# Gathering node rows during the mean passes and keeping them in DRAM for the destination stage: a two-layer graph kernel on one core

## The chip, the cores and the metric

The kernel runs on one core of one Trainium2 chip. The metric is the device time of one execution in microseconds, the median over the runs. The engines are PE (matrix), DVE (vector), ACT (scalar), POOL (GpSimd, which issues all indirect DMAs here) and SP (SyncE, which issues all plain DMAs).

## The reference, cut to what matters

There are 50,000 nodes with 128 features each (`x`) and 25,000 edges from `src` to `dst`. The first layer is a three-step graph convolution with a residual and a layer norm; the second is an attention over edges with another residual and layer norm.

```python
def _sage_conv(x, src, dst, Wl, bl, Wr):
    msg = x[src]
    summed = jax.ops.segment_sum(msg, dst, num_segments=N_NODES)
    cnt = jax.ops.segment_sum(jnp.ones((src.shape[0],), x.dtype), dst, num_segments=N_NODES)
    mean = summed / jnp.maximum(cnt, 1.0)[:, None]
    return mean @ Wl.T + bl + x @ Wr.T
h = jax.nn.relu(_sage_conv(x, src, dst, Wl0, bl0, Wr0))
h = jax.nn.relu(_sage_conv(h, src, dst, Wl1, bl1, Wr1))
x = _layernorm(x + _sage_conv(h, src, dst, Wl2, bl2, Wr2))
# attention layer: per edge, attn = (q[src] * (k[dst] + ek)) summed per head, mixed by W_exp,
# softmax over the edges of one src, times (v[dst] + ev), summed into src
x = _layernorm(x + (v_nodes - agg) @ W_out)
```

A node without incoming edges has a mean of zero, so that most nodes need only the dense part of the first layer; the nodes that are a `dst` need the means as well.

## The kernel before, in words

The edges are sorted on the core by `dst` first. Sorted edges are then worked through in NC = 49 chunks of CH = 512 edges, a chunk being TPC = 4 tiles of 128 rows; nodes in NN = 98 chunks of 512 rows. The stages follow each other:

- `mean0`: for each chunk POOL gathers four tiles of `x[src]` into the slot `c % 8` of the buffer `GX` (U = 8 slots); PE turns them, DVE sums segments with a scan (`mean_seg`, L1371), PE multiplies by the weights (`mean_prod`), DVE scales (`mean_scale`, L1378), and SP stores the product to `prod_table[0]` in sorted order (`prod_store`). PE also looks up, for each edge, where the mean of its source stands (`lookup`).
- `mean1` and `mean2` (the second and third mean pass): the same with rows gathered from `prod_table[0]` and `prod_table[1]` by `lookup`; the dense layer chain of 49 node chunks runs between the chunks of each pass on PE, ACT and DVE (`chain_t`, `chain_1`, `chain_2`, `chain_y`, `add_x`, `norm`), with SP loading x (`x_load`) and storing normed rows (`x_store`).
- `dst`: for each chunk of 512 sorted edges POOL gathers the rows `x[dst]` into `GX` (`dst_gather`, seven chunks ahead), SP loads the three products (`pl_load`), PE, ACT and DVE run the layer chain with them, and POOL scatters the normed rows to `x_prime` (`put`, L712); `settle` waits for the scatter and gives the slot of `normed` free. PE also makes another look-up per chunk here.
- `attend`: POOL gathers three times four tiles per chunk (edge features, `x_prime[src]`, `x_prime[dst]`); the dense part of the second layer for all nodes runs between the chunks.
- `rest`: POOL scatters the attended rows to the output.

Every engine has its own program, in which `run(eng, phase, stages, count)` (L111) writes out a software pipeline: each stage has a lead in chunks, and step s calls each stage for the chunk s + lead, in the order of the list. Steps outside a whole number of eights are written out; the others stand in a hardware loop of eight chunks per turn (`Fori`). A `Signal` is a semaphore (or one for each buffer, for DMAs) with the counts to wait for; `after(c)` is the count once chunk c is done, `after(c, U)` the same for eight chunks earlier, which is how a slot is known to be free. `hold` is a semaphore increment that only keeps a second wait apart from the first.

An indirect DMA takes its 128 row numbers from one column of an index tile. Inside a hardware loop POOL copies the columns of four chunks at a time from `col_i` or `lookup` into a small tile at a fixed place (`stage`, L643, BLOCK = 4) before they are used. `mean_stage` asks for the slot of the last chunk of its block (`end`) to be free, and `mean_gather` for the slot of its own chunk:

```python
pool.wait_ge(m_turned.of(end), m_turned.after(end, U))   # mean_stage
pool.wait_ge(m_turned.of(c), m_turned.after(c, U))       # mean_gather
```

Before `mean1` and `mean2` POOL waits until all products of the pass before are stored, and before `dst` until all rows of `mean2` are turned.

Of the kernel before, what the change touches and what calls it, by code (L numbers as in the profile page):

```python
# [11 lines left out]
P = 128  # L12
TPC = 4
CH = P * TPC
U = 8
BLOCK = 4
# [5 lines left out]
ZEROS = 256  # L22
DENSE = 5
# [124 lines left out]
def gnn_kernel(nc, x, src, dst, ea, Wl0, bl0, Wr0, Wl1, bl1, Wr1, Wl2, bl2, Wr2,  # L148
# [27 lines left out]
    with ExitStack() as ctx:  # L176
        def sb(name, shape, dt=F32):
            return ctx.enter_context(nc.sbuf_tensor(name, shape, dt))

        def sem(name):  # L180
            return ctx.enter_context(nc.semaphore(name))
# [82 lines left out]
        idx_a = sb("idx_a", [P, U, TPC], I32)  # L264
        idx_b = sb("idx_b", [P, U, TPC], I32)
        idx_c = sb("idx_c", [P, U, TPC], I32)
        idx_d = sb("idx_d", [P, U, TPC], I32)
# [55 lines left out]
        held = {e: sem(f"held_{e}") for e in ("sp", "pool", "dve")}  # L323
# [41 lines left out]
        MEANS = [(f"mean{i}", NC) for i in range(3)]  # L365
        CHAIN = [("dense", NN), ("dst", NC)]
# [4 lines left out]
        POOLED = [*MEANS, ("dst", NC)]  # L371
        idx_ready = signal("idx_ready", U, 1, POOLED + ATT)
        put_ready = signal("put_ready", U, 1, DST + REST)
        gathered = signal("gathered", U, 64, MEANS + DST + ATT, 0)
# [8 lines left out]
        pl_in = signal("pl_in", U, 48, DST)  # L383
# [10 lines left out]
        x_out = signal("x_out", 4, 16, NODES)  # L394
# [5 lines left out]
        ea_got = signal("ea_got", U, 64, ATT, 0)  # L400
# [21 lines left out]
        EDGE = 2  # L422

# [59 lines left out]
        def _(sp):  # L483
# [75 lines left out]
            run(sp, "mean1", [(6, flag_load), (DENSE + 8, first(x_load)), (1, prod_store), (DENSE, first(x_store))], NC)  # L559
            run(sp, "mean2", [(6, flag_load), (DENSE + 8, second(x_load)), (1, prod_store), (DENSE, second(x_store))], NC)  # L560
# [11 lines left out]
            run(sp, "dst", [(11, low_load), (4, pl_load)], NC)  # L572
# [50 lines left out]
        def _(pool):  # L623
# [19 lines left out]
            def stage(c, signal_, *copies):  # L643


                first, count = c.slot(U), BLOCK if not isinstance(c.j, int) else min(BLOCK, NC - c.index())
                for to, cols in copies:
                    last = pool.tensor_copy(to[:, first:first + BLOCK, :].rearrange("p c t -> p (c t)"),
                                            take_cols(cols, c.index() * TPC, BLOCK * TPC))
                last.then_inc(signal_.of(c), count)  # L650

            def block_of(f):

                return lambda c: f(c) if c.u % BLOCK == 0 else None

            def gather(buf, table, idx, c, sig):
                for t in range(TPC):
                    pool.indirect_dma_start(buf[:, c.slot(U), t, :], None, table,  # L658
                                            bass.IndirectOffsetOnAxis(ap=idx[:, c.slot(U), t:t + 1], axis=0)).then_inc(sig.of(c), 16)
# [4 lines left out]
            def mean_stage(c):  # L664
                end = c.ahead(BLOCK - 1)
                pool.wait_ge(m_turned.of(end), m_turned.after(end, U))
                if c.phase == "mean1":
                    more = BLOCK - 1 if not isinstance(c.j, int) else min(BLOCK, NC - c.index()) - 1
                    pool.wait_ge(look_done.of(c), look_done.after(At("mean0", c.j, c.u + more)))
                stage(c, idx_ready, (idx_a, col_i[:, V_SRC_A, :] if c.phase == "mean0" else lookup[:, :]))  # L670
# [12 lines left out]


            def dst_stage(c):
                end = c.ahead(BLOCK - 1)
                pool.wait_ge(t_done.of(end), t_done.after(end, U))
                hold(pool, "pool")
                stage(c, idx_ready, (idx_a, col_i[:, V_DST_A, :]))

            def dst_gather(c):
                pool.wait_ge(idx_ready.of(c), idx_ready.after(c))
                pool.wait_ge(added.of(c), added.after(c, U))
                hold(pool, "pool")
                gather(GX, x, idx_a, c, gathered)

            def put_stage(c):
                stage(c, put_ready, (idx_b, col_i[:, V_PUT_A if c.phase == "dst" else V_PUT_B, :]))

            def put(c):  # L700
                pool.wait_ge(put_ready.of(c), put_ready.after(c))
                if c.phase == "dst":
                    if isinstance(c.j, int) and c.index() == 0:
                        x_out.end(pool, "dense")
                    pool.wait_ge(n_done.of(c), n_done.after(c))
                    table, rows = xp, normed[:, c.slot(4), :, :]
                else:
                    pool.wait_ge(x_in.of(c), x_in.after(c))
                    table, rows = out, XN[:, c.slot(U), :, :]
                hold(pool, "pool")  # L710
                for t in range(TPC):
                    pool.indirect_dma_start(table,  # L712
                                            bass.IndirectOffsetOnAxis(ap=idx_b[:, c.slot(U), t:t + 1], axis=0),
                                            rows[:, t, :], None,
                                            bounds_check=N - 1, oob_is_err=False).then_inc(put_done.of(c), 16)

            def settle(c):
                pool.wait_ge(put_done.of(c), put_done.after(c))
                hold(pool, "pool")
                pool.sem_inc(put_free.of(c), 1)  # L720

            m_turned.end(pool, "mean2")
            run(pool, "dst", [(8, block_of(dst_stage)), (7, dst_gather), (2, block_of(put_stage)), (1, put),
                              (0, settle)], NC)
# [4 lines left out]
            def rows_used(c):  # L729

                item = c.item(3, 2)
                pool.wait_ge(a_turned.of(item), a_turned.after(item, 3 * U))

            def att_stage(c):
                rows_used(c.ahead(BLOCK - 1))
                hold(pool, "pool")
                stage(c, idx_ready, (idx_c, col_i[:, V_SRC_B, :]), (idx_a, col_i[:, V_ID_B, :]), (idx_d, lookup))

            def att_gather(c):
                pool.wait_ge(idx_ready.of(c), idx_ready.after(c))  # L740
                rows_used(c)
                hold(pool, "pool")
                gather(GX, ea, idx_a, c, ea_got)
                gather(GP, xp, idx_c, c, gathered)
                gather(GD, xp, idx_d, c, dst_got)

            run(pool, "attend", [(7, block_of(att_stage)), (6, att_gather)], NC)
# [3 lines left out]
            run(pool, "rest", [(4, block_of(put_stage)), (3, put), (0, settle)], NC)  # L751
# [3 lines left out]
        def _(pe):  # L755
# [805 lines left out]
```

## Time and profile before

| | us |
|---|---|
| median of 3 runs (2608.43 to 2609.91) | 2609.44 |
| the profiled execution | 2609.47 |
| its span, first to last instruction | 2607.7 |
| PE busy in the span | 1774.1 (68%) |
| DVE busy | 1720.8 (66%) |
| ACT busy | 1140.7 (44%) |
| POOL busy | 1783.1 (68%) |

Busy shares are averages over stages. The stages stand in this order in the span: preparation and sort until about 161 us, `mean0` until 424, `mean1` until 741, `mean2` until 1035, `dst` until 1577, `attend` until 2327, `rest` until the end. TensorE's mean granted clock is 0.854 of its full speed. What bounds a stage is read from that stage.

### The profile page before, as it was taken

What the parts mean: (1) busy time and instruction counts of PE and PEld (TensorE: products, weight loads), DVE (VectorE), ACT (ScalarE), POOL (GpSimd) and SP (SyncE); (2) the same over time, 40 slices, a digit from 0 to 9 for tenths busy, and PEclk for the clock granted to TensorE, in tenths of its full rate; (3) what the DMA queues carried; (4) which work ended last, traced back from release to release, by engine and by line L of the source; (5) the groups of instructions that cost most, each with busy time, mean ns of one, the idle gap of its engine ahead of it and who ended that gap; (6) DMA issues with size and microseconds to landing.
All of it is one profiled execution on the core that took longest, in us unless ns stands there. A gap on an engine that the chain in (4) does not pass through costs nothing.

```text
span 2607.7 us, 42523 instructions
## 1 busy us (share of the span) xinstructions
PE 1774.1 (68%) x9906; PEld 1260.5 (48%) x9906; DVE 1720.8 (66%) x5656; ACT 1140.7 (44%) x2655; POOL 1783.1 (68%) x1895
## 2 busy tenths in 40 slices
PE   4655667999979997677767664888878778770000
PEld 2334655666656665555555543555555555540000
DVE  7777886888868887655555542889788878780000
ACT  7951111555545554222222223767666666650000
POOL 0047776577757776477777777777777777766776
PEclk7558998999989999788888886999999999985555
DMA  0025665677657775544444613455444445433231
GB/s 22 1 56 153 169 161 137 183 201 201 189 172 202 201 202 168 157 125 128 130 129 130 174 44 122 150 156 152 143 149 149 145 143 156 141 97 109 92 92 51
DMA packets 367154, 357.18 MB, mean 137 GB/s; under 512 B 46580, under 2 KB 289151, under 8 KB 367011
## 3 DMA queue, kind: packets, MB, share of 16 engines
q1 hardware_dynamic: 310562, 246.60, 32.1%
q0 software_dynamic: 56448, 109.10, 15.7%
q14 instruction: 106, 0.86, 0.1%
q8 instruction: 38, 0.62, 0.1%
HBM read 232.89 MB, written 129.24 MB: 139 GB/s over the span
## 4 chain that ended last, share of the span: by engine, by line
POOL 28%; issue 24%; DVE 19%; PE 13%; ACT 9%; DMA 5%; DVEq 1%; POOLq 1%; ACTq 0%; SPq 0%
POOL hsrc L658 11%; POOL GX L658 11%; DVE stats L1333 4%; POOL out_dram L712 4%; PE bank L835 3%; DMA GX<-in_x_dram,idx_a 3%; DVE prod L1378 2%; ACT hsrc L1048 2%; DVE res L1325 2%; PE bank L839 2%; PE bank L909 2%; ACT normed L1003 2%; PE bank L757 2%; DVE mv L1338 2%; ACT normed L1004 2%
## 5 line engine op out<-in xcount | busy, mean ns | idle before, releaser
L658 POOL DMA_INDIRECT GX<-mean_product,idx_a x392 | 422.4, 1078 | 124.0 <-issue 115.7
L658 POOL DMA_INDIRECT GX<-in_x_dram,idx_a x392 | 378.8, 966 | 117.8 <-issue 109.4
L835 PE MATMUL bank<-h,wt 128*128 128x512 f32 x588 | 323.9, 662 | 0.9 <-ACT h L1022 0.9
L1033 ACT ACTIVATE logv<-mv,eps 128x4 f32<-128x4 f32 x245 | 72.2, 295 | 488.7 <-DVE mv L1338 488.7
L712 POOL DMA_INDIRECT x_prime<-normed,idx_b x196 | 199.0, 1015 | 86.0 <-issue 79.8
L712 POOL DMA_INDIRECT out_dram<-XN,idx_b x196 | 192.9, 984 | 75.7 <-issue 64.0
L658 POOL DMA_INDIRECT hsrc<-x_prime,idx_d x196 | 189.2, 965 | 59.7 <-issue 59.7
L658 POOL DMA_INDIRECT GX<-in_edge_attr_dram,idx_a x196 | 188.9, 964 | 58.6 <-issue 54.4
L658 POOL DMA_INDIRECT hsrc<-x_prime,idx_c x196 | 185.5, 946 | 59.7 <-issue 59.7
L1371 DVE TENSOR_TENSOR_SCAN seg<-flag,seg,hsrc 128x512 f32<-128x512 bf16 x98 | 126.2, 1288 | 84.0 <-ACT hsrc L1048 84.0
L855 PEld LDWEIGHTS bank<-wt,h 128*128 128x128 f32 x1176 | 150.6, 192 | 47.9 <-issue 45.4
L1128 ACT ACTIVATE normed<-bank,shift,rstd 128x128 f32<-128x128 f32 x392 | 147.4, 456 | 44.3 <-DVE shift L1529 44.1
L880 PE MATMUL bank<-wt,seg 128*128 128x128 f32 x1176 | 160.9, 281 | 6.9 <-DVE prod L1378 4.5
L757 PE MATMUL bank<-ident,hsrc 128*128 128x128 f32 x468 | 86.6, 317 | 115.7 <-DMA hsrc<-x_prime,idx_d 51.6
L1320 DVE TENSOR_TENSOR res<-bank,GX 128x512 f32<-128x512 f32 x49 | 33.9, 692 | 196.5 <-PE bank L855 196.3
L757 PE MATMUL bank<-ident,GX 128*128 128x128 f32 x392 | 72.0, 314 | 133.3 <-DMA GX<-in_x_dram,idx_a 133.2
L1349 DVE TENSOR_SCALAR normed<-res,mv,rstd 128x128 f32<-128x128 f32 x588 | 161.4, 356 | 0.0
L839 PEld LDWEIGHTS bank<-ident,hsrc 128*128 128x128 f32 x784 | 128.3, 232 | 68.2 <-issue 68.2
L757 PE MATMUL bank<-ident,XN 128*128 128x128 f32 x784 | 130.2, 293 | 38.5 <-DMA XN<-x_prime 24.3
L855 PE MATMUL bank<-wt,h 128*128 128x128 f32 x1176 | 155.2, 275 | 0.8 <-ACT h L1022 0.8
L880 PEld LDWEIGHTS bank<-wt,seg 128*128 128x128 f32 x1176 | 146.8, 196 | 13.4 <-DVE seg L1371 12.8
L869 PE MATMUL bank<-ident,GX 128*128 128x128 f32 x588 | 94.9, 285 | 85.7 <-ACT hsrc L1048 43.1
(222 smaller groups left out, 4578.5 us busy)
## 6 DMA issues: line engine op xcount, KB each, us to landing
mean_product<-prod SPq DMA_DIRECT2D x147, 256.0 KB
hsrc<-mean_product SPq DMA_DIRECT2D x147, 256.0 KB, 4.4
XN<-in_x_dram SPq DMA_DIRECT2D x98, 256.0 KB
x_prime<-normed SPq DMA_DIRECT2D x98, 256.0 KB
XN<-x_prime SPq DMA_DIRECT2D x98, 256.0 KB
out_dram<-normed SPq DMA_DIRECT2D x98, 256.0 KB
flag<-same_dst_row SPq DMA_DIRECT2D x147, 128.0 KB, 3.8
XN<-low_row SPq DMA_DIRECT2D x98, 128.0 KB, 3.7
```

The lines of the kernel that those rows point to most:

```text
L658: pool.indirect_dma_start(buf[:, c.slot(U), t, :], None, table, bass.IndirectOffsetOnAxis(ap=idx[:, c.slot(U), t:t + 1], axis=0)).then_inc ...
L712: pool.indirect_dma_start(table, bass.IndirectOffsetOnAxis(ap=idx_b[:, c.slot(U), t:t + 1], axis=0), rows[:, t, :], None, bounds_check=N - ...
L757: return pe.transpose(dst, src, ident[0:src.shape[0], 0:src.shape[0]])
L835: last = pe.matmul(psum[:, :], wt[:, T_R[i], :], before[:, c.slot(2), :], start=True, stop=not dst_phase)
L839: last = pe.matmul(psum[:, t * P:(t + 1) * P], PL[:, c.slot(U), i, t, :], ident[:, :], start=False, stop=t == TPC - 1)
L855: last = pe.matmul(y[:, t * P:(t + 1) * P], h2[:, c.slot(2), t * P:(t + 1) * P], wt[:, T_R[2], :], start=False, stop=t == TPC - 1, skip_gr ...
L869: last = pe.matmul(psum[:, t * P:(t + 1) * P], GX[:, c.slot(U), t, 0:D], ident[:, :], is_transpose=True, start=t == 0, stop=c.phase == "me ...
L880: last = pe.matmul(bank[3 + c.slot(2)][:, t * P:(t + 1) * P], seg[:, c.slot(2), t * P:(t + 1) * P], wt[:, T_L[int(c.phase[-1])], :], start ...
L1128: last = act.activation(normed[:, node.slot(4), t, :], norm_rows(node)[:, t, :], ACT.Identity, bias=shift[:, s, t:t + 1], scale=rstd[:, s, ...
L1333: last = dve.bn_stats(stats[:, s, t, :], rows[:, t, :])
L1349: last = dve.tensor_scalar(normed[:, c.slot(4), t, :], norm_rows(c)[:, t, :], mv[:, s, t, 0:1], rstd[:, s, t:t + 1], ALU.subtract, ALU.mult)
L1371: dve.tensor_tensor_scan(seg[:, c.slot(2), :], flag[:, c.slot(4), :], rows, seg[:, before.slot(2), CH - 1:CH], ALU.mult, ALU.add).then_inc ...
```

## The change: what it does

Of the 49 destination chunks, every second one (0, 2, ..., 48; NPARK = 25) no longer has its rows of x gathered in `dst`. POOL gathers them earlier, into four new buffers (`park`, PARKS = 4): three chunks before `mean1` and `mean2` each, ahead of the wait for the stored products, three behind chunk 7 of each pass, one behind each of the chunks 13, 19, 25, 31, 37 and 43, and the last behind `mean2`. SP stores each to a DRAM table `x_at_dst` (`park_store`) and loads it plainly into its slot of GX in `dst` (`parked_load`, six chunks ahead). POOL gathers the odd chunks as before, and PE waits for one signal or the other by the chunk's parity. The programs of POOL (all of it from `mean0` on) and of SP (`mean1`, `mean2`, `dst`) are written out without the hardware loop (`unrolled`), so that POOL's index columns are read where they stand: the copies of `stage`, their signals and the index tiles are gone, as are POOL's `hold` increments. Some signals now share semaphores.

```diff
+def unrolled(phase, stages, count):
+
+    for s in range(-max(lead for lead, _ in stages), count):
+        for lead, f in stages:
+            if 0 <= s + lead < count:
+                f(At(phase, (s + lead) // U, (s + lead) % U, s + lead == count - 1))
...
+    parked = dram("x_at_dst", (-(-NC // 2), P, TPC * D))
...
-        idx_a = sb("idx_a", [P, U, TPC], I32)
...
+        park = sb("park", [P, PARKS, TPC, D])
...
+        def parks_behind(phase):
+
+            first = {"mean1": 0, "mean2": 12}[phase]
+            after = {-1: 3, U - 1: 3} | {k: 1 for k in range(13, NC, 6)}
+            order, at = {}, first
+            for k in sorted(after):
+                order[k] = [parking(i) for i in range(at, at + after[k])]
+                at += after[k]
+            return order
+
+        def parking(i):
+
+            return At("park", 0, i, per=NC)
...
-            run(sp, "mean1", [(6, flag_load), (DENSE + 8, first(x_load)), (1, prod_store), (DENSE, first(x_store))], NC)
...
+            def park_store(one):
+                sp.wait_ge(park_in.of(one), park_in.after(one))
+                hold(sp, "sp")
+                sp.dma_start(parked[one.index()], park[:, one.slot(PARKS), :, :].rearrange("p t d -> p (t d)")).then_inc(park_out.of(one), 48)
+
+            def parks_stored(phase):
+                order = parks_behind(phase)
+                when = {}
+                for k, ones in order.items():
+                    for i, one in enumerate(ones):
+                        when.setdefault(1 + i if k < 0 else k + i, []).append(one)
+
+                def f(c):
+                    for one in when.get(c.index(), ()):
+                        park_store(one)
+                return f
+
+            unrolled("mean1", [(6, flag_load), (DENSE + 8, first(x_load)), (6, parks_stored("mean1")), (1, prod_store), (DENSE, first(x_store))], NC)
+            unrolled("mean2", [(6, flag_load), (DENSE + 8, second(x_load)), (6, parks_stored("mean2")), (1, prod_store), (DENSE, second(x_store))], NC)
+            park_store(parking(NPARK - 1))
...
-            run(sp, "dst", [(11, low_load), (4, pl_load)], NC)
+            def parked_load(c):
+                if c.index() % 2 == 0:
+                    one = parking(c.index() // 2)
+                    if c.index() < U:
+                        last = At("mean2", 0, NC - 1 - (NC - 1 - c.index()) % U)
+                        sp.wait_ge(m_turned.of(last), m_turned.after(last))
+                    else:
+                        sp.wait_ge(added.of(c), added.after(c, U))
+                    hold(sp, "sp")
+                    sp.wait_ge(park_out.of(one), park_out.after(one))
+                    hold(sp, "sp")
+                    sp.dma_start(GX[:, c.slot(U), :, :], parked[one.index()].rearrange("p (t d) -> p t d", t=TPC)).then_inc(parked_in.of(c.chunk(2)), 16)
+
+            unrolled("dst", [(11, low_load), (6, parked_load), (4, pl_load)], NC)
...
             def mean_gather(c):
-                pool.wait_ge(idx_ready.of(c), idx_ready.after(c))
                 pool.wait_ge(m_turned.of(c), m_turned.after(c, U))
-                hold(pool, "pool")
-                gather(GX, x if c.phase == "mean0" else prod_table[int(c.phase[-1]) - 1], idx_a, c, gathered)
+                if c.phase == "mean0":
+                    gather(GX, x, col_i[:, V_SRC_A, :], c, gathered)
+                else:
+                    if c.phase == "mean1":
+                        pool.wait_ge(look_done.of(c), look_done.after(At("mean0", c.j, c.u)))
+                    gather(GX, prod_table[int(c.phase[-1]) - 1], lookup, c, gathered)
+
+            def park_gather(one):
+                if one.index() >= PARKS:
+                    last = parking(one.index() - PARKS)
+                    pool.wait_ge(park_out.of(last), park_out.after(last))
+                rows = col_i[:, V_DST_A, :]
+                for t in range(TPC):
+                    at = 2 * one.index() * TPC + t
+                    pool.indirect_dma_start(park[:, one.slot(PARKS), t, :], None, x,
+                                            bass.IndirectOffsetOnAxis(ap=rows[:, at:at + 1], axis=0)).then_inc(park_in.of(one), 16)
 
             for i in range(3):
                 if i:
+                    for one in parks_behind(f"mean{i}")[-1]:
+                        park_gather(one)
                     m_stored.end(pool, f"mean{i - 1}")
                     pool.wait_ge(zero_out, 16 * (4 + 2 * ZEROS // P))
-                run(pool, f"mean{i}", [(1, block_of(mean_stage)), (0, mean_gather)], NC)
+                    more = parks_behind(f"mean{i}")
+                    for c in range(NC):
+                        mean_gather(At(f"mean{i}", 0, c))
+                        for one in more.get(c, ()):
+                            park_gather(one)
+                else:
+                    unrolled("mean0", [(0, mean_gather)], NC)
+            park_gather(parking(NPARK - 1))
...
             def dst_gather(c):
+                if c.index() % 2 == 0:
+                    return
...
-            run(pool, "dst", [(8, block_of(dst_stage)), (7, dst_gather), (2, block_of(put_stage)), (1, put),
-                              (0, settle)], NC)
+            unrolled("dst", [(7, dst_gather), (1, put), (0, settle)], NC)
...
-            run(pool, "attend", [(7, block_of(att_stage)), (6, att_gather)], NC)
+            unrolled("attend", [(6, att_gather)], NC)
...
             def chain_t(c):
                 if c.phase == "dst":
-                    pe.wait_ge(gathered.of(c), gathered.after(c))
+                    half, sig = c.chunk(2), dst_in if c.u % 2 else parked_in
+                    pe.wait_ge(sig.of(half), sig.after(half))
                     rows_turned(GX, c)
```

## Rows read from the trace of the kernel before

**Rows 1.** Stretch, its us, busy us (instructions) of PE, PEld, DVE, ACT, POOL; PEclk, DMA, GB/s.
```profile
161.00:440.00 279.00, 165.61 (x1425) 148.05 (x1425) 226.72 (x725) 34.34 (x63) 200.89 (x221) 0.90 0.57 146
440.00:738.00 298.00, 272.42 (x1470) 188.14 (x1470) 231.53 (x735) 159.49 (x343) 202.44 (x197) 0.98 0.67 189
738.00:1060.00 322.00, 277.51 (x1502) 190.95 (x1502) 239.46 (x768) 159.51 (x343) 232.80 (x230) 0.96 0.66 188
...
1100.00:1540.00 440.00, 305.05 (x1635) 230.23 (x1634) 235.50 (x970) 124.13 (x256) 340.70 (x357) 0.83 0.46 128
...
1580.00:2330.00 750.00, 594.80 (x3092) 411.71 (x3092) 601.21 (x1920) 491.08 (x1209) 571.55 (x627) 0.94 0.49 145
```

**Rows 2.** The page's costliest groups: busy us, mean ns | idle before, releaser.
```profile
L658 POOL DMA_INDIRECT GX<-mean_product,idx_a x392 | 422.4, 1078 | 124.0 <-issue 115.7
L658 POOL DMA_INDIRECT GX<-in_x_dram,idx_a x392 | 378.8, 966 | 117.8 <-issue 109.4
...
L712 POOL DMA_INDIRECT x_prime<-normed,idx_b x196 | 199.0, 1015 | 86.0 <-issue 79.8
```

**Rows 3.** The destination stage in order of time: first put, one chunk, last put.
```profile
1095.70 1.02 POOL L712 DMA_INDIRECT x_prime<-normed,idx_b  x1 [24.11 <-issue]
...
1188.52 0.95 POOL L658 DMA_INDIRECT GX<-in_x_dram,idx_a  x1 [0.30 <-DMA x_prime<-normed,idx_b]
...
1191.13 1.11 PE L757 MATMUL bank<-ident,GX 128*128 128x128 f32 x4 [4.54 <-DMA GX<-in_x_dram,idx_a]
...
1198.34 1.04 PE L909 MATMUL bank<-dst_table,XN 128*128 128x256 bf16 x8
...
1201.31 1.24 DVE L1349 TENSOR_SCALAR normed<-res,mv,rstd 128x128 f32<-128x128 f32 x4
...
1575.44 0.98 POOL L712 DMA_INDIRECT x_prime<-normed,idx_b  x1 [0.30 <-issue]
```

**Rows 4.** Waits of the whole span: us in total, times, longest us.
```profile
PE bank L757 <- DMA GX<-in_x_dram,idx_a: 133.2, 40, 7.8
...
POOL idx_a L648 <- PE bank L873: 37.8, 9, 15.6
...
POOL idx_a L648 <- DMA mean_product<-prod: 34.4, 2, 20.9
```

**Rows 5.** POOL in order of time at the passes' borders: start, length, [idle before].
```profile
409.89 0.95 POOL L658 DMA_INDIRECT GX<-in_x_dram,idx_a  x1 [0.30 <-issue]
...
425.50 0.96 POOL L658 DMA_INDIRECT GX<-mean_product,idx_a  x1 [0.89 <-POOL idx_a L648]
...
718.62 1.55 POOL L658 DMA_INDIRECT GX<-mean_product,idx_a  x1 [0.30 <-issue]
...
742.14 0.96 POOL L658 DMA_INDIRECT GX<-mean_product,idx_a  x1 [0.88 <-POOL idx_a L648]
...
1022.46 0.94 POOL L658 DMA_INDIRECT GX<-mean_product,idx_a  x1 [0.30 <-issue]
```

**Rows 6.** DVE's segment scan beside POOL's gathers, in order of time.
```profile
491.44 1.85 POOL L658 DMA_INDIRECT GX<-mean_product,idx_a  x1 [0.30 <-issue]
...
764.34 1.28 DVE L1371 TENSOR_TENSOR_SCAN seg<-flag,seg,hsrc 128x512 f32<-128x512 bf16 x1 [0.69 <-ACT hsrc L1048]
...
764.76 1.62 POOL L658 DMA_INDIRECT GX<-mean_product,idx_a  x1 [0.30 <-issue]
```

**Rows 7.** PE's last turn of the third mean pass, in order of time.
```profile
1033.70 1.02 PE L873 MATMUL bank<-hsrc,wt 128*128 128x512 f32 x2
```

**Rows 8.** POOL at copies of index columns, first mean pass and attention.
```profile
219.19 0.19 POOL L648 COPY idx_a<-col_i 128x16 int32 x1 [1.59 <-PE bank L869]
...
1623.29 0.94 POOL L658 DMA_INDIRECT hsrc<-x_prime,idx_d  x1 [0.30 <-issue]
...
1624.86 0.96 POOL L658 DMA_INDIRECT GX<-in_edge_attr_dram,idx_a  x1 [0.16 <-issue]
```

**Rows 9.** The page's DMA issues: count, KB each, us to landing.
```profile
flag<-same_dst_row SPq DMA_DIRECT2D x147, 128.0 KB, 3.8
```

More of the change, by code:

```diff
@@ L322, in gnn_kernel @@
         go = sem("go")
-        held = {e: sem(f"held_{e}") for e in ("sp", "pool", "dve")}
+        held = {e: sem(f"held_{e}") for e in ("sp", "dve")}
         pool_const = sem("pool_const")
@@ L365, in gnn_kernel @@
         MEANS = [(f"mean{i}", NC) for i in range(3)]
+        NPARK = -(-NC // 2)
+        PARK = [("park", NPARK)]
         CHAIN = [("dense", NN), ("dst", NC)]
@@ L370, in gnn_kernel @@
         ATT2, ATT3 = [("attend", 2 * NC)], [("attend", 3 * NC)]
[L371 to L374, printed above, removed]
+        gathered = signal("gathered", U, 64, MEANS + ATT, 0)
+        dst_in = signal("dst_in", 4, 64, [("dst", NC - NPARK)], 0)
         m_turned = signal("m_turned", 2, 1, MEANS)
@@ L393, in gnn_kernel @@
         n_done = signal("n_done", 2, 1, CHAIN)
-        x_out = signal("x_out", 4, 16, NODES)
+        x_out = parked_in = signal("x_out_or_parked_in", 4, 16, [("dense", NN), ("dst", NPARK), ("attend", NN)])
         e_done, e_out = signal("e_done", 1, 1, ATT), signal("e_out", 2, 16, ATT)
@@ L641, in _ @@
             pool.wait_ge(pool_const, CONST)
[L643 to L654, printed above, removed]
@@ L656, in gather @@
-            def gather(buf, table, idx, c, sig):
+            def gather(buf, table, cols, c, sig):
                 for t in range(TPC):
+                    at = c.index() * TPC + t
                     pool.indirect_dma_start(buf[:, c.slot(U), t, :], None, table,
-                                            bass.IndirectOffsetOnAxis(ap=idx[:, c.slot(U), t:t + 1], axis=0)).then_inc(sig.of(c), 16)
+                                            bass.IndirectOffsetOnAxis(ap=cols[:, at:at + 1], axis=0)).then_inc(sig.of(c), 16)
@@ L662, in _ @@
             pool.wait_ge(value_kept, 1)
[L664 to L670, printed above, removed]
@@ L691, in dst_gather @@
-            def dst_gather(c):
[L692 to L698, printed above, removed]
+                    more = parks_behind(f"mean{i}")
[5 more added lines that the diff above has]
+                    unrolled("mean0", [(0, mean_gather)], NC)
@@ new lines, in _ @@
+            park_gather(parking(NPARK - 1))
+            def dst_gather(c):
+                if c.index() % 2 == 0:
+                    return
+                if c.index() < U:
+                    last = At("mean2", 0, NC - 1 - (NC - 1 - c.index()) % U)
+                    pool.wait_ge(m_turned.of(last), m_turned.after(last))
+                else:
+                    pool.wait_ge(added.of(c), added.after(c, U))
+                for t in range(TPC):
+                    at = c.index() * TPC + t
+                    pool.indirect_dma_start(GX[:, c.slot(U), t, :], None, x,
+                                            bass.IndirectOffsetOnAxis(ap=col_i[:, V_DST_A, at:at + 1], axis=0))\
+                        .then_inc(dst_in.of(c.chunk(2)), 16)
@@ L700, in put @@
             def put(c):
-                pool.wait_ge(put_ready.of(c), put_ready.after(c))
                 if c.phase == "dst":
-                    if isinstance(c.j, int) and c.index() == 0:
+                    if c.index() == 0:
                         x_out.end(pool, "dense")
                     pool.wait_ge(n_done.of(c), n_done.after(c))
-                    table, rows = xp, normed[:, c.slot(4), :, :]
+                    table, rows, cols = xp, normed[:, c.slot(4), :, :], col_i[:, V_PUT_A, :]
@@ L707, in put @@
                 else:
                     pool.wait_ge(x_in.of(c), x_in.after(c))
-                    table, rows = out, XN[:, c.slot(U), :, :]
-                hold(pool, "pool")
+                    table, rows, cols = out, XN[:, c.slot(U), :, :], col_i[:, V_PUT_B, :]
                 for t in range(TPC):
-                    pool.indirect_dma_start(table,
-                                            bass.IndirectOffsetOnAxis(ap=idx_b[:, c.slot(U), t:t + 1], axis=0),
+                    at = c.index() * TPC + t
@@ L714, in put @@
+                    pool.indirect_dma_start(table, bass.IndirectOffsetOnAxis(ap=cols[:, at:at + 1], axis=0),
                                             rows[:, t, :], None,
@@ L718, in settle, with att_gather @@
                 pool.wait_ge(put_done.of(c), put_done.after(c))
-                hold(pool, "pool")
                 pool.sem_inc(put_free.of(c), 1)
-            m_turned.end(pool, "mean2")
-            run(pool, "dst", [(8, block_of(dst_stage)), (7, dst_gather), (2, block_of(put_stage)), (1, put),
-                              (0, settle)], NC)
+            unrolled("dst", [(7, dst_gather), (1, put), (0, settle)], NC)
             put_done.end(pool, "dst")
             look_done.end(pool, "dst")
-            def rows_used(c):
+            def att_gather(c):
                 item = c.item(3, 2)
                 pool.wait_ge(a_turned.of(item), a_turned.after(item, 3 * U))
[L734 to L745, printed above, removed]
-            run(pool, "attend", [(7, block_of(att_stage)), (6, att_gather)], NC)
+                gather(GX, ea, col_i[:, V_ID_B, :], c, ea_got)
+                gather(GP, xp, col_i[:, V_SRC_B, :], c, gathered)
+                gather(GD, xp, lookup, c, dst_got)
+            unrolled("attend", [(6, att_gather)], NC)
             x_out.end(pool, "attend")
-            run(pool, "rest", [(4, block_of(put_stage)), (3, put), (0, settle)], NC)
+            unrolled("rest", [(3, put), (0, settle)], NC)
             put_done.end(pool, "rest")
```

15 lines of the change are left out of this document (3 added, 12 removed).

## The prediction

> **What bounds the kernel now.** I read the table of stages first [rows 1]. GpSimd (POOL) does not look saturated on the page, but it never shows its gaps: every indirect DMA is followed by 0.30 us in which the next is prepared, so one gather of 128 rows costs 0.95 + 0.30 = 1.25 us and a chunk of four 5.0 us. The reader should put that cadence against each stage, busy time plus 0.30 us per DMA. First mean pass: 200.9 busy and some 208 gaps, 263 of 279 us; POOL sets the time. Destination stage (dst): the page's groups give 0.966 + 0.30 = 1.27 us for a gather of x and 1.015 + 0.30 = 1.31 us for a put [rows 2]; four and four make 10.3 us, and the stage runs from its first put at 1095.70 to the end of its last at 1576.42, 480.7 us for 49 chunks [rows 3]. POOL sets it, and PE says so too: 133.2 us of waiting for gathered rows of x [rows 4]. Attention: 571.6 busy and 588 gaps, 748 of 750 us [rows 1], again POOL. The second and third mean pass are different. There POOL does wait for others: 37.8 us on PE for a free slot of GX, 34.4 us for the products to be stored [rows 4], and the gaps ahead of 424 and 742 us are visible in POOL's timeline [rows 5]. PE is busy 272 us of 298 us there [rows 1].
>
> A second thing must be seen in those passes: gathers of the product tables have a mean of 1078 ns against 0.95 us undisturbed [rows 2]. One in four is long, as the 1.85 us at 491.44, and the long ones overlap the segment scan of DVE. Early in the third pass the scan ends at 765.62 and the gather 0.76 us later, at a place where the slots ahead have all been freed by the pass before, so that no wait can be meant [rows 6]. So the gather is blocked by the scan, it does not wait. The excess is 422.4 - 392 x 0.95 = 50 us over 98 scans, 0.51 us per chunk.
>
> The Trainium skill, "SBUF — State Buffer", section "Who interferes with whom", goes further: a VectorE instruction with two SBUF inputs, as this scan with the flags and hsrc, contends with a GpSimd instruction that reads SBUF, and the one that comes second is blocked for the whole of the first. By that rule every scan of 1.28 us would catch a gather of a 1.25 us cadence, on average in its middle, an estimate of 0.64 us per chunk; the trace agrees that the gather ends just after the scan, but has 0.51. By the rule the two passes would lose 13 us more than below and the forecast would be 2554, inside its own range; I take the row.
>
> **The change, part by part.** *Moved:* 25 chunks x 4 = 100 gathers of x leave dst. 12 chunks go to each of the two passes (three while the pass before drains, three after the eighth chunk, six spread), and one behind the third pass. At 1.25 us they are 125 us of POOL time; POOL's waits there are 37.8 + 34.4 = 72 us [rows 4]. So they do not all fit, and the passes become bound by POOL. I therefore follow POOL alone.
>
> Second pass. The first pass's last gather ends at 410.84. The three early parks follow: 0.3 + 12 x 1.25 = 15.3, so the first gather of the pass comes at 426.1, against 425.50 [rows 5]. Its last one ends 245 (196 gathers) + 45 (9 parks) + 25 (49 scans x 0.51) later: 741.1, against 720.2. The same sum for before, without parks and with the 15.6 us wait and its share of the short ones [rows 4], gives 718, so the terms are complete within 2 us. Third pass: three parks in the drain, first gather at 756.4 against 742.14; last one ends 245 + 45 + 25 later, 1071.4 against 1023.4. It lands 1.7 us after its end (issued at 1188.52 for 0.95, used at 1191.13 in [rows 3]). So the last turn of the pass starts near 1073 against 1033.70 [rows 7]: 39 us late. Lower bound: no delay, if the blocking vanished. Upper bound: once POOL has no lead, each turn, and 2 us later its scan, falls at a fixed place in POOL's cadence, and each chunk may lose 0.9 us instead of 0.51: 41 chunks x 0.4 = 16, so 55 us. I take the middle of 39 and 55, nearer the rows: 46.
>
> *Removed from dst:* of the 168 gathers that follow the first put, 84 go (chunks 7, 9, ... 47 remain). 84 x 1.27 = 106 us. The others were in the stretch before the first put, where POOL had 24 us of idle time [rows 3], and gain nothing: that start is look-ups and the layer chain, and moves with the pass's end.
>
> Is POOL still the bound there? A pair of chunks now costs 8 puts and 4 gathers, 15.6 us. PE is busy 305.05 us in 440 us, or 42 chunks: 7.25 us per chunk at a granted clock of 0.83 [rows 1], 14.5 per pair. It fits by 1.1 us. The loop: gather of chunk c, PE step, add, norm, put of c - 4. In the trace this takes from 1189.47 to 1202.55, 13.1 us [rows 3]; its cover was two puts and two gathers, 20.6, and becomes two puts and a gather, 15.6. Fits by 2.5 us. DVE has 235.5/42 = 5.6 us per chunk. So I take POOL's rate, and keep PE's slower step for the range: without waiting, the step from 1191.13 to 1199.38 took 8.25 us [rows 3], 16.5 per pair.
>
> *Added DMAs:* 25 stores and 25 loads of 256 KB on SP. The engines' share is 0.67 and 0.66 in the passes and 0.46 in dst [rows 1]; 12 parks add 6 MB read and written to 56 MB, so under 0.8. I cost them at nothing: the store has four park buffers behind it, the load is asked for two chunks ahead of PE (16 us against some 4 us). If the cover is gone, see the rival on SP.
>
> *Wait added on SP:* park_store waits for the park's four gathers; behind it stand flag_load of the next chunk, prod_store and x_store. With POOL leading it is met at once.
>
> *Flat code and removed copies:* the 0.30 us gap is the same in the loop and in the unrolled tails (718.62, 1022.46), so flat code itself saves and costs nothing. A copy hides in the gap but for 0.06 us; what it cost was waiting. First pass: 2.2 us beyond the usual gap around 219.19 [rows 8], and the small change: 3 us. Attention: three copies stretch one gap to 0.63 us, 12 x 0.33 [rows 8], with the first block 4.5 us. Rest: 1 us. GpSimd's and SP's sem_incs fall inside gaps: nothing.
>
> Sum: +46 - 106 - 3 - 4.5 - 1 = -68.5. The profiled execution took 2609.47 us (span 2607.7 and 1.8 around it; the median is 2609.44, the same). Forecast 2541 us; its own range 2522 to 2560 from the bounds of the passes.
>
> **Rivals.** *PE paces dst.* If PE keeps the slower step, a pair takes 16.5 instead of 15.6: 24.5 x 0.9 = 22 us; with the full blocking in the passes 10 more: 2573. For it: PE's clock in dst is 0.83, and it idles before each gathered chunk still. Against it: with fewer waits the clock should rise, as in the passes, where it is 0.98.
>
> *The passes hide the parks.* If the long gathers are waits for slots after all, POOL has 50 us more to give, 122 in all, and the third pass ends on time: 2609.5 - 106 - 8.5 = 2495. Against it stands the gather at 764.76.
>
> *SP stands behind the parks (slower).* Without lead, POOL issues park k after gather k, but SP asks for it when the product of k - 6 is out; SP sits, and then flag k + 1 must still be issued (1.5 us) and land (3.8 us, [rows 9]): 5.3 us from the park's landing, against 5.0 for the gather of k + 1 and 2.4 for its turn and copy. That hides it by 2 us. If flags, or products with their four buffers, come later than this, every park delays the pass. It decides at 68.5/24 = 2.9 us per park; with the whole 5.3 exposed, 24 x 5.3 = 127: 2668.
>
> **How the numbers follow.** Forecast 0.55, PE 0.22, hidden parks 0.12, SP 0.07; the remaining 0.04 for SP in part, near no change. Faster by over 0.2% (5.2 us, about what a measurement of this kernel can tell from no change): 0.55 + 0.22 + 0.12 = 0.89; same 0.04; slower 0.07. The range reaches up over the PE case and down to the upper half of the hidden one: 2505 to 2590 leaves out 0.06 + 0.04 + 0.07 = 0.17.
>
> **What will show it.** POOL without gaps of over 3 us from the second pass to the third's end; last gather of the passes near 741 - 3 and 1071 + 4; PE waiting for mean_product rows, of which its waits now show none; first put of dst some 46 us later than 1095.70; dst from first to last put in 375 us, PE's wait for x cut to odd chunks. I am wrong if the third pass ends on time, if PE in dst never waits, or if SP's issues of flags trail DVE's scans.

## The result, and the profile after

The changed kernel takes 2540.53 us (median of 4, 2538.48 to 2548.04), the kernel before, run beside it, 2608.93 (4 runs, 2606.14 to 2609.91). The ratio is 0.9745 with a 95% interval of 0.9723 to 0.9766: faster by 68 us. Forecast: 2541. The profiled execution took 2539.86, its span is 2538.1; the two profiled spans, 2607.7 and 2538.1, differ by 69.6, and all that follows is made against them.

First the stages, as in [rows 1]: stretch, its us, busy us (instructions) of PE, PEld, DVE, ACT, POOL; clock, DMA share, GB/s.

```profile
440.00:738.00 298.00, 264.80 (x1429) 183.74 (x1428) 226.59 (x727) 157.83 (x339) 232.02 (x217) 0.96 0.69 200
738.00:1060.00 322.00, 272.43 (x1437) 190.11 (x1438) 224.86 (x714) 159.57 (x338) 249.63 (x238) 0.92 0.66 195
```

In the first of these stretches, the second mean pass, POOL is busy 232 instead of 202 us, and 217 gaps of 0.30 us bring that to 297 of 298. It is full. Next POOL in order of time at the borders that [rows 5] and [rows 3] show of before: start, length, idle before it.

```profile
404.77 0.94 POOL L698 DMA_INDIRECT GX<-in_x_dram,col_i  x1 [0.30 <-issue]
406.01 0.94 POOL L720 DMA_INDIRECT park<-in_x_dram,col_i  x1 [0.30 <-issue]
...
421.00 0.95 POOL L698 DMA_INDIRECT GX<-mean_product,lookup  x1 [0.30 <-issue]
...
736.80 1.04 POOL L698 DMA_INDIRECT GX<-mean_product,lookup  x1 [0.30 <-issue]
...
753.78 0.94 POOL L698 DMA_INDIRECT GX<-mean_product,lookup  x1 [0.31 <-issue]
...
1068.50 0.94 POOL L698 DMA_INDIRECT GX<-mean_product,lookup  x1 [0.30 <-issue]
...
1137.71 1.02 POOL L765 DMA_INDIRECT x_prime<-normed,col_i  x1 [47.72 <-DVE normed L1388]
...
1515.36 0.98 POOL L765 DMA_INDIRECT x_prime<-normed,col_i  x1 [0.30 <-issue]
```

The parks close the gap at 406 without a pause. The second pass goes from 421.00 to 737.84, the third from 753.78 to 1069.44: 317 and 316 us, where before took 294.7 and 281.3 [rows 5]. The first put of dst comes 42.0 us later than before, and dst takes 378.6 us from first put to the end of the last, against 480.7 [rows 3]. Behind it, from there to the first put of the last stage, 743.7 us against 751.6; that stage takes 1.5 less. Together +42.0 - 102.1 - 7.9 - 1.5 = -69.5, which is the difference of the spans to 0.1.

Last the waits of the whole span that answer to [rows 4]: us in total, times, longest.

```profile
PE bank L908 <- DMA GX<-mean_product,lookup: 66.4, 15, 8.0
...
PE bank L795 <- DMA GX<-in_x_dram,col_i: 59.2, 15, 6.0
```

TensorE now waits for product rows, which it never did before, and its wait for rows of x in dst has fallen from 133.2 us to 59.2. In the stretch from 406 to 1089 us POOL's longest wait is 0.3 us. The bound of the two passes has moved to POOL.

### The profile page after: what moved, and what is told of

Read it like the earlier page. It is cut to its first block, busy times and chain, and to the rows that moved or that the text cites. A ratio compares the mean times of both kernels' runs of the same rounds, so it can differ in the third digit from the quotient of the medians.

```text
span 2538.1 us, 40507 instructions
## 1 busy us (share of the span) xinstructions
PE 1743.3 (69%) x9906; PEld 1246.3 (49%) x9906; DVE 1716.6 (68%) x5656; ACT 1139.1 (45%) x2655; POOL 1755.0 (69%) x1778
## 4 chain that ended last, share of the span: by engine, by line
POOL 38%; issue 19%; DVE 19%; PE 12%; DMA 5%; ACT 5%; DVEq 1%; SPq 0%; POOLq 0%; ACTq 0%
POOL GX L698 20%; POOL hsrc L698 6%; POOL out_dram L765 6%; POOL park L720 3%; PE bank L948 2%; DMA GX<-in_x_dram,col_i 2%; DVE stats L1372 2%; ACT normed L1042 2%; ACT normed L1043 2%; PE bank L874 2%; POOL x_prime L765 2%; PE bank L795 2%; PE bank L878 1%; DVE hsrc L1523 1%; PE bank L919 1%
## 5 line engine op out<-in xcount | busy, mean ns | idle before, releaser
L698 POOL DMA_INDIRECT GX<-mean_product,lookup x392 | 414.8, 1058 | 119.5 <-issue 118.6
L698 POOL DMA_INDIRECT GX<-in_x_dram,col_i x196 | 186.2, 950 | 210.6 <-issue 209.4
L765 POOL DMA_INDIRECT x_prime<-normed,col_i x196 | 197.0, 1005 | 118.9 <-DVE normed L1388 65.9
L765 POOL DMA_INDIRECT out_dram<-XN,col_i x196 | 193.1, 985 | 75.8 <-issue 49.0
L698 POOL DMA_INDIRECT GX<-in_edge_attr_dram,col_i x196 | 187.6, 957 | 61.7 <-issue 59.3
L698 POOL DMA_INDIRECT hsrc<-x_prime,lookup x196 | 188.9, 964 | 59.7 <-issue 59.7
L698 POOL DMA_INDIRECT hsrc<-x_prime,col_i x196 | 185.6, 947 | 59.7 <-issue 59.7
L795 PEld LDWEIGHTS bank<-ident,XN 128*128 128x128 f32 x784 | 102.5, 153 | 97.0 <-issue 92.0
L1023 PE MATMUL bank<-wt,hsrc 128*128 128x128 f32 x784 | 120.3, 303 | 33.7 <-ACT normed L1167 33.5
L1023 PEld LDWEIGHTS bank<-wt,hsrc 128*128 128x128 f32 x784 | 108.9, 214 | 70.2 <-issue 70.2
```

The lines of the kernel that those rows point to most:

```text
L765: pool.indirect_dma_start(table, bass.IndirectOffsetOnAxis(ap=cols[:, at:at + 1], axis=0), rows[:, t, :], None, bounds_check=N - 1, oob_is ...
L795: return pe.transpose(dst, src, ident[0:src.shape[0], 0:src.shape[0]])
L1023: last = pe.matmul(bank[6][:, t * P:(t + 1) * P], node_t[:, node.slot(4), t * P:(t + 1) * P], wt[:, T_OUT, :], start=True, stop=True)
```

## The experiments

Each is timed against the kernel before on the same chip; ratios have their 95% interval. "After" is the changed kernel, and every edit is one of it where nothing else is said; of each edit the lines that matter are shown. The runs stand on several chips, on which the medians of before lie between 2604.5 and 2609.9 us, so the times of two runs on different chips compare to some 5 us. By the ratios, the gains of 73, 17, 45 and 80 us named below are 69, 16, 44 and 79.

**How many chunks are parked: 0, 13, 37.** Nothing parked, with the flat code kept:

```
-        PARK = [("park", NPARK)]
+        PARK = [("park", 0)]
...
-                if c.index() % 2 == 0:
-                    return
```

> GpSimd's and SyncE's code flat as in the changed kernel, but nothing parked: all 49 dst chunks are gathered by GpSimd in the dst stage as before. Theory A (GpSimd's gathers and puts are a fixed amount of work; the change gains by filling its idle time in the two passes): only what the flat code itself saves is left, which in the trace of after was 5.1 us in mean0, 7.0 us in attention and 1.4 us in rest, so 2609 - 13 = 2595 us (2588 to 2602). Rival F (the flat code makes the gain, the parks are neutral): the time of after, 2540 us.

Measured: 2595.76 us, ratio 0.9945 [0.9929, 0.9962]. The flat code is worth 14 us, and the parks the other 54.

Every fourth chunk parked, and then three in four:

```
+        PLACES = list(range(0, NC, 4))
...
-                if c.index() % 2 == 0:
+                if c.index() in PLACES:
```

> 13 chunks parked instead of 25 (every fourth): three ahead of each of the two passes, three inside each, one behind. Theory A: a pass issues 208 gathers, 208 x 1.25 = 260 us, and the scan's blocking of 0.51 us in each of 49 chunks adds 25: 285 us, which is under the 294.7 us that the 2nd pass took before, and 4 above the 281.3 us of the 3rd, so the passes cost 0 to 6 us; dst loses 52 gathers x 1.27 = 66 us; flat code 13 us. 2609 - 66 - 13 + 6 = 2536 us (2528 to 2548): half the parks give the whole gain, since from the 13th on each only moves work. Rival P (every parked chunk earns its share of the 54 us that after gains beyond the flat code): 13/25 of it, 2595 - 28 = 2567 us.

Measured: 2539.32 us, ratio 0.9727 [0.9711, 0.9743]. Half the parks give the whole gain. The third pass's last gather starts at 1021.2 us, against 1006.5 with nothing parked, but the first put of dst comes at 1090.5, against 1090.0: POOL issues later, and nothing behind it does, so 13 parks cost the passes nothing. dst takes 422.8 us from first to last put. The other 12 parks take 44 us from it and make the first put 47 us later.

```
-        PLACES = list(range(0, NC, 4))
+        PLACES = [c for c in range(NC) if c % 4 != 3]
```

> 37 chunks parked instead of 25 (three in four), singles behind every third chunk. Theory A: 24 more gathers in each pass at 1.25 us are 30 us each, 60 us together; dst has 48 gathers fewer, 48 x 1.27 = 61 us, but only as long as GpSimd sets its pace: TensorE is busy 284 of the 378 us there, so dst can't go much under 320 us and I expect it 45 to 60 us shorter. 2540 + 60 - 52 = 2548 us (2538 to 2565). Rival P (each parked chunk earns its share): 2540 - 26 = 2514 us. Rival PE (TensorE already sets dst's pace in after): 2540 + 60 = 2600 us.

Measured: 2602.12 us, ratio 0.9966 [0.9955, 0.9978]. The forecast of theory A missed by 54 us, and the time is that of rival PE. The passes went as expected (first put of dst 57 us later than in after), but dst did not get shorter. The row groups the puts of dst: length of one in ns (least, median, most), first and last start.

```profile
L770 POOL DMA_INDIRECT x_prime<-normed,col_i x196: 981/985/1297, 1194.4 to 1577.8; - x196
```

dst takes 384 us, 6 more than in after, although POOL has 40 instructions fewer there. Rival PE would explain it, but the waits of TensorE and of POOL in that stretch show something else too:

```profile
PE bank L800 <- DMA GX<-in_x_dram,col_i: 66.3, 11, 7.7
...
POOL x_prime L770 <- DVE normed L1393: 131.4, 32, 57.6
```

TensorE waits for the rows of the 12 chunks that are still gathered, some 6 us for each, and POOL waits for normalized rows, 74 us beside the first wait of 57.6. If each waits for the other, that is a loop, and the next edit tests it.

**The place of a dst gather in POOL's queue.** That loop is held by an order: the gather of chunk c + 6 stands behind the put of chunk c - 1 and ahead of that of c.

```
-            unrolled("dst", [(7, dst_gather), (1, put), (0, settle)], NC)
+            unrolled("dst", [(8, dst_gather), (1, put), (0, settle)], NC)
```

> As with 37 parked chunks (2602 us, where dst did not get shorter: 383 us from first to last put, GpSimd waiting 74 us for normalized rows and TensorE 66 us for rows of the 12 gathered chunks), with one edit: GpSimd issues a dst gather one chunk earlier, ahead of the put of seven chunks before instead of six. Theory L (dst is held by the loop put - gather - landing - TensorE - VectorE - put through the order of GpSimd's queue): the rows come about 7 us earlier, TensorE no longer waits, dst takes 320 to 345 us: 2602 - 50 = 2552 us (2540 to 2570). Rival PE (TensorE and what feeds it set dst at some 380 us): 2600 us.

Measured: 2529.32 us, ratio 0.9702 [0.9686, 0.9718], 73 us less than without the edit and below the range of theory L.

```profile
L770 POOL DMA_INDIRECT x_prime<-normed,col_i x196: 975/982/1373, 1190.7 to 1503.4; - x196
```

And TensorE's wait in that stretch:

```profile
PE bank L800 <- DMA GX<-in_x_dram,col_i: 13.5, 6, 3.1
```

dst takes 314 us, and POOL's 236 instructions there, 238.1 us busy and as many gaps of 0.30, make 309 of it: it is at POOL's rate. So TensorE was not what held dst at 384, and my floor of 320 us for it was too high as well. The granted clock rose with it, from 0.88 to 0.96 of full speed in the stretch from 1195 to 1500 us, and TensorE's mean matrix instruction there fell from 161 to 150 ns. The same edit in after:

> The changed kernel with the one edit of the last experiment: each dst gather one chunk earlier in GpSimd's queue. Theory A (with 25 parks GpSimd's own work sets dst: 196 puts and 96 gathers at about 1.28 us are 374 us, of 377.7 from first to last put): 2540 - 4 = 2536 us (2530 to 2541). Rival L (dst is held by the same loop as with 37 parks; GpSimd waits 22 us there): 2518 us.

Measured: 2523.63 us, ratio 0.9682 [0.9664, 0.97], 17 us better than after and much nearer the rival. My count was wrong: of the 96 gathers only 84 come after the first put, and 280 instructions need 280.4 us busy and 280 gaps of 0.30, 364 us, not 374. So 14 us of the 378.6 in after were the loop. With the edit dst takes 360.9 us for 276 instructions (275.97 busy and 83 of gaps: 359), and POOL's waits for normalized rows behind the first put fall from 18.2 to 1.7 us.

**SyncE behind the parks.**

```
-                        when.setdefault(1 + i if k < 0 else k + i, []).append(one)
+                        when.setdefault(1 + i if k < 0 else k + i + 3, []).append(one)
```

> SyncE asks for each park's store three chunks later, when its rows have landed, so that the product stores, the x loads and x stores behind it in SyncE's order wait for nothing. In after SyncE waits 144 us for parks' rows in 14 waits. Theory A: these waits hide, since what is behind them isn't due: 2540 us, within 0.3% (2534 to 2548). Rival S (SyncE's waits delay the passes): two passes shorter by a visible part of 144 us, 2400 to 2530 us.

Measured: 2550.2 us, ratio 0.9772 [0.9753, 0.9791]. Nothing is gained; the median is 10 us above after's and 2 above theory A's range, though the two intervals overlap. SyncE's queue in both passes, first of after, then with the late stores:

```profile
SPq L462 <- DVE normed L1388: 144.4, 53, 4.7
SPq L462 <- DMA park<-in_x_dram,col_i: 144.3, 14, 16.4
SPq L462 <- DVE prod L1417: 93.3, 50, 6.1
```

```profile
SPq L462 <- DVE normed L1388: 251.0, 92, 4.6
SPq L462 <- DVE prod L1417: 161.3, 93, 6.2
...
SPq L462 <- DMA park<-in_x_dram,col_i: 0.3, 1, 0.3
```

The 144 us behind parks are gone and reappear as waits for the next normalized rows and products. So the park was named only because it came first in the queue, and what stood behind it would have waited anyway. The 8.8 us of its profiled span are spread over all stages, attention and the last one among them. The median gather there takes 947 ns instead of 944 and the median put 985 instead of 982, which over POOL's 1778 instructions is an estimate of 5 us; what makes these longer, and the rest, stays open.

**The idle start of dst.** Four parks less, and their chunks' rows gathered straight into the buffers in the 47.7 us in which POOL waits for the first put:

```
-        NPARK = -(-NC // 2)
+        NPARK, PLACES = 17 + 4, -(-NC // 2)
...
-                if c.index() % 2 == 0:
+                if c.index() % 2 == 0 and c.index() >= U:
                     return
```

> 21 chunks parked instead of 25: those of dst's chunks 8, 10, ... 48. The rows of chunks 0, 2, 4, 6 are gathered by GpSimd straight into their buffers at the start of dst, where it stands idle for 47.7 us in after until the first normalized rows come. Theory A (what counts is GpSimd time that is filled): each pass issues 8 gathers fewer, 8 x 1.25 = 10 us each; the 16 gathers, 20 us, fit into the idle start. 2540 - 20 = 2520 us (2514 to 2528). Rival (the start of dst waits for these rows, or SyncE's passing-on of the signal is late): 2540 us or more.

Measured: 2522.46 us, ratio 0.9679 [0.9662, 0.9695]. The first put comes at 1119.5 us, 18.2 before after's, and the stage is as long as there.

**The scan and the gathers.**

```
-                    rows = take_cols(hsrc, c.index() * CH, CH)
+                    rows = bank[5][:, :]
```

> In the two passes VectorE's scan reads the chunk's sums in PSUM instead of ScalarE's copy in SBUF (so bias and relu are left out of what it sums; every instruction stays, and TensorE's next turn waits for the scan). Theory A (the scan with two SBUF inputs holds up one gather a chunk, 0.51 us on average, 25 us a pass): the passes fall by 25 us each until TensorE sets them again, near 296 and 285 us from first to last gather instead of 316: 2540 - 20 - 25 = 2495 us (2488 to 2512), with no gather over 1.2 us in the passes. Rival W (the long gathers wait for something else that the scan's place doesn't change): 2540 us, gathers' mean still 1.06 us.

Measured: 2495.06 us, ratio 0.9577 [0.956, 0.9593]. A scan and the gather that it meets, early in the third pass, first of after (hsrc), then with the scan reading PSUM (bank):

```profile
789.00 1.28 DVE L1410 TENSOR_TENSOR_SCAN seg<-flag,seg,hsrc 128x512 f32<-128x512 bf16 x1 [1.11 <-ACT hsrc L1087]
...
789.14 1.89 POOL L698 DMA_INDIRECT GX<-mean_product,lookup  x1 [0.31 <-issue]
```

```profile
791.12 1.28 DVE L1411 TENSOR_TENSOR_SCAN seg<-flag,seg,bank 128x512 f32<-128x512 bf16 x1 [0.60 <-ACT hsrc L1088]
...
792.03 0.94 POOL L698 DMA_INDIRECT GX<-mean_product,lookup  x1 [0.30 <-issue]
```

In after the gather that starts 0.14 us behind the scan's start takes 1.89 us and ends 0.75 us after it. It is so throughout: of all POOL's gathers there between 420 and 1090 us, the 80 that start between 0.12 and 1.05 us behind the start of one of the 98 scans all end 0.74 to 0.77 us behind its end, and the 74 gathers of over 1.1 us are among them. Those that start in the microsecond before it, or up to 0.09 us behind it, take 1.00 us at most. With one operand in PSUM the scan has the same length and the gathers beside it keep their 0.94, as the one that starts 0.91 us behind the scan above; the longest of the 392 takes 1.08 us. The scan versions here and in the next run leave bias and relu out of what they sum; the three versions after that sum the rows of the reference. The last gather of the second pass ends 26 us earlier, at 712.14, that of the third 50. The profile of after holds the same comparison: the scans of the first mean pass read PSUM, and its 196 gathers have a mean of 950 ns.

> The same edit in the kernel before, where TensorE and its chain set the passes. Theory A: the gathers' mean in the passes falls from 1078 to about 950 ns, and the time stays, 2609 us (2600 to 2620), since GpSimd's time isn't what the passes wait for there. Rival W: the mean stays at 1078 ns. Rival V (the scan's block delays the chain itself): 2609 - 50 = 2560 us.

Measured: 2600.48 us, ratio 0.9981 [0.9972, 0.9991]. The gathers' mean is as forecast; the page's group:

```profile
L658 POOL DMA_INDIRECT GX<-mean_product,idx_a x392 | 371.9, 949 | 129.7 <-issue 113.1
```

50 us of POOL's busy time vanish, and the kernel gains 5. The same blocking is worth 45 us where POOL is the bound of the passes, and a ninth of that where it isn't. The expectation's "stays" was a little wrong: in the profiled execution, the fastest of its ten (2595.31 us), the last gather of the third pass starts at 1008.5 instead of 1022.5, and the first put comes at 1085.0 instead of 1095.7.

**All of it together.** Chunks 0 to 7 gathered at the start of dst, 26 others parked, gathers one chunk earlier:

```
+        PLACES = [c for c in range(U, NC) if c % U in (0, 1, 2, 4, 6)]
```

> All rows of dst's chunks 0 to 7 gathered straight into their buffers at the idle start of dst, 26 of the chunks 8 to 48 parked (13 around the 2nd pass, 12 around the 3rd, one behind), dst gathers one chunk earlier. Theory A: passes (196 + 40) x 1.25 + 25 = 320 and (196 + 36) x 1.25 + 25 = 315 us, 4 above after; dst has 15 chunks to gather, (196 + 60) x 1.28 = 328 us against 378: 2540 + 4 - 50 = 2494 us (2486 to 2508). Rival PE (something else holds dst at 350 us or more): 2516 us and up.

Measured: 2502.86 us, ratio 0.9607 [0.9591, 0.9623]. dst takes 340 us, not 328: the 256 instructions cost 257.1 us busy and 77 of gaps, 334, and 6 are waits. Then the scan of the third pass from PSUM:

```
-                h = take_cols(hsrc, c.index() * CH, CH)
+                h = take_cols(hsrc, c.index() * CH, CH) if i < 2 else bank[5][:, :]
```

> As best_no_psum, and in the 3rd mean pass ScalarE's relu is written back into its PSUM bank, where the scan reads it (nothing later needs these rows; TensorE's next turn waits for the scan). Theory A: no gather is held up there, GpSimd's 232 gathers are 290 us and TensorE sets about 285: the pass falls from 315 to 290 us: 2494 - 25 = 2469 us (2460 to 2482). Rival (the new wait of TensorE takes it back): 2494 us.

Measured: 2483.2 us, ratio 0.9526 [0.951, 0.9542]: 20 us less, where 25 were expected; the forecast also started from 2494 instead of the 2502.86 measured. And that of the second pass, with the copy behind it:

```
+            def mean_copy(c):
+                if c.phase == "mean1":
+                    act.wait_ge(m_seg.of(c), m_seg.after(c))
+                    act.activation(take_cols(hsrc, c.index() * CH, CH), bank[5][:, :], ACT.Copy).then_inc(m_h.of(c), 1)
```

> As best_psum_last_pass, and the same in the 2nd pass, where the rows are needed later, so ScalarE copies them to SBUF after the scan and TensorE's next turn waits for that copy. Theory A: the pass falls from 320 us to what GpSimd and TensorE need, 295 us, less what the copy on the chain of a chunk takes back (turn, relu, scan, copy some 4.5 us of a chunk's 6): 2469 - 18 = 2451 us (2440 to 2470). Rival (the copy holds TensorE): 2469 us or more.

Measured: 2460.22 us, ratio 0.9441 [0.9425, 0.9457]: another 23 us. This version beats both kernels, by 144 us and, going by the medians, by 80. Its passes, columns as above:

```profile
421.50:741.00 319.50, 283.62 (x1552) 196.10 (x1550) 241.85 (x786) 190.42 (x395) 239.68 (x254) 0.97 0.72 212
741.00:1024.00 283.00, 261.40 (x1427) 181.98 (x1426) 226.54 (x726) 157.43 (x339) 214.13 (x227) 0.98 0.69 209
```

The passes carry 25 chunks of parks and end at 1024.9, where those of before end at 1023.4. POOL is still full in them (239.68 + 254 x 0.30 = 316 of 319.5), now without blocks.

## Why the prediction was right, and where it was not

- *Second and third pass become POOL's.* Right. From the first gather of a pass to the end of its last I had 245 + 45 + 25 = 315 us; 317 and 316 were measured, and POOL has no gap. The experiment with 13 parks bounds where it begins: 13 fit free of cost, 25 do not.
- *The scan blocks a gather, 0.51 us a chunk.* Right, and shown: the PSUM scan takes the block away and 45 us with it. In after the 392 gathers and 100 parks take 414.8 + 104.3 us, 51.7 more than at 0.95 each: 0.53 for each of 98 scans. The Trainium skill, "SBUF — State Buffer", section "Who interferes with whom", puts the block down to VectorE's two SBUF inputs. Here the length of the scan stayed at 1.28 us, the gathers went back to 0.94, and only one operand moved: the trace agrees on the operands. The estimate of 0.64 us that the prediction worked out from the Trainium skill was too high, the row of before better. The trace shows why: the gather is not held for the whole of the scan. One that starts up to 0.09 us behind the scan's start is not held at all, and a held one ends 0.75 us behind the scan's end, less than its own 0.94. Nor is a scan seen to be held by a gather that came first: the longest of the 98 scans takes 1.35 us.
- *The passes' end, 46 us late.* Nearly. The last turn of the third pass starts at 1072.80 instead of 1033.70, 39.1 us later, and since the first pass ends 5.1 earlier the passes themselves cost 44. The fear behind the raise from 39, blocks of 0.9 us a chunk, did not come true; what stands in its place is a few terms of 1 to 2 us (blocked parks, rows landing). That 46 is near is therefore luck. The first put is +42.0, against 46 - 3, because a term was missing: from last turn to first put it now takes 64.9 us instead of 62.0. The granted clock of that stretch is 0.70 instead of 0.78 of full speed, and PE is busy 43.1 instead of 40.1 us in it; the turn at its head follows a wait of 1.7 us for rows.
- *dst falls by 106 us.* 102.1. Two errors nearly cancel: the removed work was under-sized and a wait left out. POOL's own time, busy and one gap of 0.30 us for each DMA, falls from 478 to 364 us, by 114: some 109 for 84 gathers, 1.30 each and not 1.27, and 5 for the copies of index columns. The prediction left the flat code at nothing in this stage; with nothing parked it alone brings dst from 480.7 to 475.4 us. Then POOL's waits rise from 2 to 14 us. The step that failed is "Fits by 2.5 us": the loop through POOL's queue was costed from one chunk of before, in which PE had no queue behind it, and it does not fit. One place earlier in the queue took that wait away (17 us), and with 37 parks 73 us.
- *PE paces dst* (rival, 2573). Refuted as a cause: with 37 parks and the gathers ahead dst ran in 314 us. As I had it against the rival, the clock rises when the waits go: in dst from 0.82 before to 0.88 in after and 0.95 there.
- *SP stands behind the parks* (rival, 2668). Refuted, though "it is met at once" was wrong: SP waited 144 us there, and taking these waits away gained nothing.
- *The passes hide the parks* (rival, 2495). Refuted in after. The scan from PSUM then took 2495.06 us: without the block POOL has the 50 us that the rival had counted on, but the rival had supposed that there was no block. That it is the same microsecond is chance.
- *Flat code.* First mean pass -5.1 instead of -3 (its last gather ends at 405.71, before at 410.84), attention -7.9 instead of -4.5, the last stage -1.5 instead of -1. All of that was under-sized; alone it is worth 14 us, against 8.5 forecast.

The sum came within 1 us of the measured time because errors of up to 4 us cancelled: against the forecast the first put is 1 us early, dst 3.9 us long, attention 3.4 and the last stage 0.5 us short.

## What to carry to other kernels

When one engine's issue time bounds several stages, moving its work between them gains only what fills its idle time; count that time first, and park no more than fits. Behind that point look for what blocks the engine, and for the order of its queue: an operand moved to PSUM gave 45 us and a gather moved one place 17, where twelve more parks gave nothing. A wait in a profile may only name what came first in a queue; whether it costs anything is seen when it is taken away, as with the late stores.

## What the runs showed of the hardware

A scan with one operand in PSUM took as long as with both in SBUF (1.28 us), and left the indirect DMAs beside it alone: 949 ns on average instead of 1078. With both in SBUF, a gather that started 0.12 to 1.05 us behind the scan's start ended 0.75 us behind its end, whatever its start. TensorE's granted clock went with how it was fed: in dst with 37 parks 0.88 of full speed while it waited for rows, 0.96 when these came one chunk sooner.
